# Mixture-of-experts routing by rank sums, with the weights in the gathered rows and the residual additions on VectorE

**Profiler page.** One profiled execution on the slowest core, in us unless ns is written; L12 is line 12 of the kernel. 1 busy time (PEld: TensorE's weight loads), 2 busy tenths in 40 slices (PEclk: granted clock), 3 DMA queues, 4 the chain that ended last, 5 costly groups with the idle time before them and its releaser, 6 DMA issues.

```text
span 402.9 us, 9860 instructions
## 1 busy us (share of the span) xinstructions
PE 341.8 (85%) x2990; PEld 231.9 (58%) x2990; DVE 280.8 (70%) x836; ACT 198.0 (49%) x415; POOL 209.6 (52%) x278
## 2 busy tenths in 40 slices
PE   7499899999999999999999999919799976777850
PEld 5377677777777777777753444405355655555620
DVE  5969999999999999987331999999942332323120
ACT  2667787788778777878547453433302100000000
POOL 4566556655765575565125354956633054455441
PEclk9979999999999999999999999978999988888585
DMA  7708411111111101111103601110103466666422
GB/s 168 206 2 243 117 33 31 20 32 31 32 20 32 31 19 33 31 32 34 35 27 86 191 26 45 54 52 0 52 2 120 152 164 161 159 159 154 98 26 26
DMA packets 46196, 29.57 MB, mean 73 GB/s; under 512 B 25440, under 2 KB 43152, under 8 KB 46176
## 3 DMA queue, kind: packets, MB, share of 16 engines
q1 hardware_dynamic: 43104, 25.12, 22.9%
q0 software_dynamic: 3072, 4.20, 6.1%
HBM read 18.81 MB, written 10.49 MB: 73 GB/s over the span
## 4 chain that ended last, share of the span: by engine, by line
DVE 24%; issue 20%; PE 17%; POOL 16%; DMA 16%; ACT 3%; POOLq 1%; SPq 1%; DVEq 0%; ACTq 0%
DMA out<-YE,idx 14%; POOL QKT L387 6%; POOL rstd L377 5%; DVE OBV L1144 4%; POOL XH L366 3%; PE PS L754 3%; PE PS L810 2%; POOL KBD L225 2%; PE PS L809 2%; PE PS L743 2%; DMA pickf<-const_pick 2%; DVE OA L1134 1%; PE PS L879 1%; PE PS L688 1%; PE PS L728 1%
## 5 line engine op out<-in xcount | busy, mean ns | idle before, releaser
L366 POOL TENSOR_TENSOR XH<-XH,zero 128x128 f32<-128x128 f32 x64 | 28.0, 459 | 56.8 <-ACT XH L499 56.8
L469 POOL DMA_INDIRECT out<-YE,idx x16 | 25.3, 1582 | 50.9 <-DMA out<-YE,idx 31.3
L754 PE MATMUL PS<-ZT,WS 128*112 128x512 f32 (+1 forms) x96 | 43.5, 596 | 0.0
L377 POOL TENSOR_TENSOR rstd<-var_in,neghalf 128x3 f32<-128x3 f32 (+2 forms) x40 | 31.0, 775 | 24.0 <-DVE negmean L987 18.9
L1022 DVE TENSOR_REDUCE MX<-PS 128x16 bf16<-128x1024 f32 x32 | 38.9, 1216 | 6.4 <-PE PS L710 6.3
L632 ACT ACTIVATE SE<-PS 112x128 f32<-112x128 f32 x16 | 4.4, 277 | 71.7 <-PE PS L879 71.7
L688 PE MATMUL PS<-QKT,KBD 64*128 64x128 f32 x512 | 38.1, 289 | 0.0
L743 PE MATMUL PS<-WO,OT 128*128 128x256 f32 x128 | 36.2, 405 | 0.5 <-issue 0.5
L387 POOL TENSOR_TENSOR QKT<-rp 128x384 f32<-128x384 f32 x32 | 32.8, 1025 | 4.2 <-PE PS L696 1.8
L536 ACT ACTIVATE PT<-PS 128x1024 f32<-128x1024 f32 x32 | 32.2, 1008 | 4.0 <-PE PS L696 4.0
L688 PEld LDWEIGHTS PS<-QKT,KBD 64*128 64x128 f32 x512 | 31.9, 191 | 2.2
(11 more groups left out here) (162 smaller groups left out, 787.6 us busy)
## 6 DMA issues: line engine op xcount, KB each, us to landing
W<-w SPq DMA_DIRECT2D x16, 352.0 KB, 3.4
z_rows<-Z SPq DMA_DIRECT2D x32, 128.0 KB, 1.7
out<-OUTB SPq DMA_DIRECT2D x16, 256.0 KB, 2.2
VBD<-ctx SPq DMA_DIRECT2D x128, 8.0 KB, 2.0
X<-x SPq DMA_DIRECT2D x1, 2048.0 KB, 11.8
W<-w SPq DMA_DIRECT2D x16, 112.0 KB, 3.4
X<-x SPq DMA_DIRECT2D x1, 1024.0 KB, 6.9
W<-w SPq DMA_DIRECT2D x16, 64.0 KB, 3.6
```

What stands on the lines that cost most here:

```text
L366: pool.tensor_tensor(hs[:, :, 1 - h, :], xs[:, :, h, :], zero[:, :].unsqueeze(1).to_broadcast([P, 16, 8]), ALU.add).then_inc(swap_done, 1)
L377: pool.tensor_tensor(rstd[:, q, lo:hi], var_in[:, q, lo:hi], neghalf[:, lo:hi], ALU.pow).then_inc(rstd_done, 1)
L754: last = pe.matmul(B[bank][0:hi - lo, :], WS13[:, c, lo:hi], ZT[:, c, cols], start=(c == 0), stop=(c == 1))
```

**Timings so far.**

| what | us |
|---|---|
| median of 3 runs (lowest to highest) | 405.0 (404.0 to 405.95) |
| the profiled execution: time, span of the trace | 405.61, 402.9 |
| TensorE busy 216.5 to 246.7, 246.7 to 262.6, 262.6 to 292.1 us | 29.98, 15.90, 18.10 |
| VectorE busy in the same three stretches | 25.73, 15.52, 29.11 |
| TensorE granted clock in the same three stretches | 1.00, 1.00, 0.88 |
| GpSimd busy from 216.5 to 292.1 us | 44.9 (15.27 + 11.70 + 17.94) |
| gate logits (L781), 32 products from 216.49 us | 3.64 |
| down products of block 4 (L809, L810), 275.14 to 280.06 us | 4.9 |
| from 321.7 us to the end of the span | 81.2 |

**Task.**

```python
logits = xt @ gate_w.T
scores = sqrt(softplus(logits))
_, idx = top_k(scores + gate_b, 2)            # two experts for each token
w = scores[idx] / sum(scores[idx])
pos = running count of earlier pairs of the same expert; valid = pos < 128
buf[e, pos] = xt                              # at most 128 tokens for each expert
h = silu(buf @ W1[e].T) * (buf @ W3[e].T)
y = sum over a token's two pairs of w * valid * (h @ W2[e].T)
shared = (silu(xt @ Ws1.T) * (xt @ Ws3.T)) @ Ws2.T    # for every token
x = x + y + shared                            # xt is layernorm(x)
```

**Modification.** Places are found by rank. The hot masks are kept for each of the two choices (`HOT`) and, summed, in expert order (`ME`); a scan over the tiles and two accumulating products give every pair's place in B[5]. A comparison with a row of 0 to 127 (`iotab`) makes one one-hot row for each of 64 groups of pairs (`OH`), and 64 dispatch products of 32 columns sum tile and position into the lists. Empty slots are filled through `OHF` and `vacant`. The weights no longer go through the dispatch: they are stored as 16 extra columns of `z_rows`, so a gathered row is 272 numbers long and brings its weight. VectorE adds the residuals of all 8 blocks straight from PSUM (`res`) and makes the silu products of blocks 6 and 7 (`h`); GpSimd keeps those of blocks 0 to 5. Half of the gate logits moves into the end of the attention pipeline.

```diff
-        z_rows = nc.dram_tensor("z_rows", [TOK, D], f32).ap()
+        z_rows = nc.dram_tensor("z_rows", [TOK, D + E], f32).ap()
...
 # SyncE
-            with sp.Fori(0, BLOCKS - LATE) as n:
...
+            for m in range(BLOCKS):
                 for k in range(2):
-                    sp.wait_ge(res_done, n * 2 + (k + 1))
-                    store_res(n, k, 0, res_stored[k])
...
+                    sp.wait_ge(res_done, m * 2 + k + 1)
+                    sp.dma_start(out_v[m * 2 + k, :, :, :], OUTB[:, m % 2, k, :]...).then_inc(res_stored[m % 2], 16)
+                if m == 1:
+                    sp.wait_ge(weighed, 1)
+                    sp.dma_start(z_rows...[:, :, D:D + E], WD[:, :]...).then_inc(w_stored, 16)
...
 # GpSimd
-            block_h(2, 0)
-            block_res(1, False)
-            block_h(3, 1)
-            weight_rest(0)
-            weight_rest(1)
-            block_res(2, False)
-            block_h(4, 0)
-            block_res(3, False)
-            tile_codes(0)
-            block_h(5, 1)
-            tile_codes(1)
-            block_res(4, False)
-            tile_codes(2)
-            tile_codes(3)
-            block_h(BLOCKS - 2, 0)
+            for m in range(2, BLOCKS - 2):
+                block_h(m, m % 2)
...
+            pool.wait_ge(w_stored, 16)
+            pool.wait_ge(lists_done, 1)
             for e in range(WRING):
                 gather(e)
-            gather(WRING)
...
-                if e and WRING + e < E:
-                    gather(WRING + e)
+                if e and WRING + e - 1 < E:
+                    gather(WRING + e - 1)
...
 # TensorE
             def block_down(m, q):
-                if m > BLOCKS - LATE:
-                    pe.wait_ge(late_res_done, (m - (BLOCKS - LATE)) * 2)
-                else:
-                    after(pe, dn_copied, m * 2)
+                after(pe, res_done, m * 2)
...
+            def places():
+                pe.wait_ge(mask_done, 1)
+                pe.matmul(B[5][:, :], trib[:, :], ME[:, :], start=True, stop=False)
+                pe.wait_ge(scan_done, 1)
+                pe.matmul(B[5][:, :], onesb[:, :], SE_n[:, :], start=False, stop=True)
+                pe.matmul(B[6][:, 0:E].unsqueeze(2), onesb[:, :], SE_n...[:, :, TILES - 1:TILES], start=True, stop=True).then_inc(placed, 1)
+            def fills():
+                pe.wait_ge(fill_hot, 1)
+                for e in range(E):
+                    last = pe.matmul(B[6][:, E + e:E + e + 1], OHF[:, e, :], posb[:, :], ...)
             def dispatch(c):
...
-                        last = pe.matmul(bank[:, 0:NV * 64], OA[:, c % 2, i * 2 + h, :, :]..., OBV[:, c % 2, i * 2 + h, :, :]...)
+                for g in range(c * 16, c * 16 + 16):
+                    last = pe.matmul(B[7][:, 0:2 * E], OH[:, g, :], RV[:, g, :, :]...)
...
             block_down(2, 0)
-            prefix()
+            places()
             block_gu(4)
             block_down(3, 1)
             block_gu(5)
-            dispatch(0)
+            fills()
             block_down(4, 0)
-            dispatch(1)
+            for c in range(4):
+                dispatch(c)
             block_gu(6)
-            dispatch(2)
-            dispatch(3)
             block_down(5, 1)
-            lists()
             block_gu(7)
...
+            block_down(BLOCKS - 2, 0)
             expert_t(0, 0)
-            block_down(BLOCKS - 2, 0)
             expert_gu(0, 0)
             block_down(BLOCKS - 1, 1)
 # VectorE, in its order: scores, res(0), the two best, ME, the scan, then
+            link(dve.tensor_tensor(te(WD[:, :]), te(SC[:, :]), en(ME[:, :]), ALU.mult))
...
+            dve.tensor_tensor(te(WD[:, :]), te(WD[:, :]), per_tile(wsum[:, :]), ALU.mult).then_inc(weighed, 1)
+            res(1)
+            dve.wait_ge(placed, 1)
+            link(dve.tensor_tensor(T2..., HOT..., per_rank(en(B[5][:, :])), ALU.mult))
...
+            link(dve.tensor_reduce(slot[:, :], T2..., AX.X, ALU.add))
...
+            for e in range(E):
+                ins = dve.tensor_scalar(OHF[:, e, :], iotab[:, :], fpos[:, e:e + 1], None, ALU.is_equal)
+            ins.then_inc(fill_hot, 1)
+            dve.tensor_tensor(RV[:, :, 0, :]..., HOT..., rcc("tile", TILES)..., ALU.mult)
             for c in range(4):
...
-                dve.tensor_tensor(OA[:, c % 2, :, :, :], iat..., quarter(hib, c, 16), ALU.is_equal)
...
-                dve.tensor_tensor(OBE[c % 2], ibt..., quarter(lob, c, 8), ALU.is_equal).then_inc(coded, 1)
...
-                for v in range(3):
-                    last = dve.tensor_tensor(OBV[:, c % 2, :, v, :]..., OBE[c % 2], quarter(wv[v], c, 8), ALU.mult)
-                last.then_inc(hot_done, 1)
+                for g in range(c * 16, c * 16 + 16):
+                    ins = dve.tensor_scalar(OH[:, g, :], iotab[:, :], slot[:, g:g + 1], None, ALU.is_equal)
+                ins.then_inc(hot_done, 1)
+                if c == 1:
+                    res(2)
+            dve.wait_ge(filled, 1)
+            link(dve.tensor_tensor(vacant[:, :], vacant[:, :], B[6][:, E:2 * E], ALU.mult))
+            res(3)
             dve.wait_ge(dispatched, 4)
...
+            dve.tensor_tensor(idx[:, :], sums[:, 0:E], vacant[:, :], ALU.add).then_inc(lists_done, 1)
+            res(4)
...
-            late_res(0)
-            for c, n in ((0, IA), (1, IB)):
-                dve.tensor_tensor(H[0:n, 1, c, :], GA[0:n, 1, c, :], UA[0:n, 1, c, :], ALU.mult).then_inc(late_h_done, 1)
+            h(BLOCKS - 2, 0)
+            res(BLOCKS - 3)
+            h(BLOCKS - 1, 1)
+            res(BLOCKS - 2)
             xe(0, 0)
-            late_res(1)
             he(0, 0)
-            late_res(2)
+            res(BLOCKS - 1)
```

More of the change, by code:

```diff
@@ L55, in xattn_moe_kernel @@
     WARM = (7, 3, 4)
-    LATE = 3
     WRING = 4
@@ L124, in xattn_moe_kernel @@
         W2 = keep(ff, "W2", [P, WRING, 2, D], f32)
-        XG = keep(ff, "XG", [P, WRING, D], f32)
+        XG = keep(ff, "XG", [P, WRING, D + E], f32)
         GB = keep(ff, "GB", [P, E], f32)
-        RW = [keep(ff, f"RW{i}", [P, TILES * E], f32) for i in range(7)]
-        RS = [keep(ff, f"RS{i}", [P, TILES], f32) for i in range(4)]
-        MB = keep(ff, "MB", [P, TILES * E], bf16)
+        NT = TILES * E
+        KEY, ABS, EX, LG, SR, SC, WD = (keep(ff, f"RW{i}", [P, NT], f32) for i in range(7))
@@ L130, in xattn_moe_kernel @@
+        best = keep(ff, "best", [P, TILES], f32)
+        wsum = keep(ff, "wsum", [P, TILES], f32)
+        EQ = keep(ff, "EQ", [P, NT], bf16)
+        HOT = keep(ff, "HOT", [P, 2, NT], bf16)
+        ME = keep(ff, "ME", [P, NT], bf16)
+        SE_n = keep(ff, "SE_n", [P, NT], bf16)
+        anew = keep(ff, "anew", [P, NT], f32)
         trib = keep(ff, "trib", [P, P], bf16)
         onesb = keep(ff, "onesb", [P, P], bf16)
-        cnt = keep(ff, "cnt", [P, E], f32)
-        slot_i = keep(ff, "slot_i", [P, TILES * E], i32)
@@ L134, in xattn_moe_kernel @@
[L134 to L152, removed]
+        iotab = keep(ff, "iotab", [P, P], bf16)
+        posb = keep(ff, "posb", [P, 1], bf16)
+        T2 = keep(ff, "T2", [P, 2, NT], f32)
+        slot = keep(ff, "slot", [P, 2 * TILES], f32)
+        OH = keep(ff, "OH", [P, 2 * TILES, P], bf16)
@@ L153, in xattn_moe_kernel @@
+        RV = keep(ff, "RV", [P, 2 * TILES, 2, E], bf16)
+        fpos = keep(ff, "fpos", [P, E], f32)
+        OHF = keep(ff, "OHF", [P, E, P], bf16)
+        vacant = keep(ff, "vacant", [P, E], f32)
+        sums = keep(ff, "sums", [P, 2 * E], f32)
         idx = keep(ff, "idx", [P, E], i32)
-        wslot = keep(ff, "wslot", [P, E], f32)
         XE = keep(ff, "XE", [P, 2, 2, P], f32)
@@ L238, in xattn_moe_kernel @@
         exp_done, ln_done, sqrt_done = sem("exp_done"), sem("ln_done"), sem("sqrt_done")
[L239 to L247, removed]
+        mask_done, scan_done, placed, weighed = sem("mask_done"), sem("scan_done"), sem("placed"), sem("weighed")
+        fill_hot, filled, pos_hot, hot_done, dispatched, lists_done = (
+            sem("fill_hot"), sem("filled"), sem("pos_hot"), sem("hot_done"), sem("dispatched"), sem("lists_done"))
+        gu_done, silu_done, pool_h_done, h_done, dn_done, res_done = (
+            sem("gu_done"), sem("silu_done"), sem("pool_h_done"), sem("h_done"), sem("dn_done"), sem("res_done"))
+        w_stored = sem("w_stored")
         res_stored = [sem(f"res_stored{i}") for i in range(2)]
-        late_stored = [sem(f"late_stored{i}") for i in range(LATE)]
         w_in = [sem(f"w_in{i}") for i in range(WRING)]
@@ L327, in _ @@
             out_v = out.rearrange("(n j p) c -> n p j c", j=2, p=P)
-            def store_res(n, k, slot, stored):
-                sp.dma_start(out_v[n * 2 + k, :, :, :], OUTB[:, slot, k, :].rearrange("p (j c) -> p j c", j=2)).then_inc(stored, 16)
-            with sp.Fori(0, BLOCKS - LATE) as n:
+            for m in range(BLOCKS):
                 for k in range(2):
-                    sp.wait_ge(res_done, n * 2 + (k + 1))
```

(161 more changed lines are left out.)

146 lines of the change are left out of this document (17 added, 129 removed).

**Outcome.** Change in run time: +6.0%.

The changed kernel takes 428.89 us in the median of 4 executions (425.64 to 431.43), against 404.5 us (403.4 to 405.95): a ratio of 1.0596, with a 95% interval of 1.05 to 1.0692. It is slower. In this document medians are taken over all executions of a kernel, and ratios with their intervals only over those that are not over 1.5% above its fastest. Its profiled execution took 426.78 us, with a span of 424.9 us.

A forecast was written before the change was run, and what follows sets the result against it. VectorE's routing was taken to set the order from about 222 to 292 us, with 81 us of serial scatter-adds behind. Sum: 11.4 + 5.7 + 1.8 - 6 - 6 - 1.5 - 2 - 1 = 2.4 us less, 402.5 us, range 395 to 409.

The forecast's parts named there:

- TensorE's waits: Ahead of down products on TensorE: new waits for VectorE's residual additions, 6 us at block 2, 6 at block 3, 1.5 at block 4.
- The clock behind a wait: TensorE restarting after a gap at a lower clock: about 1 us added, as at the first dispatch (3.67 against 2.35 us).
- The scatter stage: Sixteen scatter-adds at the end, each waiting for the one before: their 81 us stay, with rows 64 bytes longer to gather.
- The dispatch: Dispatch products on TensorE shrink from 320 to 32 columns: 10.7 us become say 5 us, 5.7 us saved.
- The terms for the gate logits: Half of the gate logits (3.64 us) moves ahead: 1.8 us saved.
- the first expert's copy: The first expert's copy stands behind a residual addition: 2 us added.
- The comparisons: 48 rank comparisons of 128x128 in bf16, taken at 0.13 us each, which with rank sums hold up block 3's down product.
- the forecast's way to a slower kernel: Comparisons at 0.23 us meet GpSimd's silu products: block 3 waits 5 us longer, second restart 1.3 us; 409 us; chance slower 0.28.

**Why the prediction was wrong.**

The forecast was 402.5 us, 2 us faster; measured were 428.9 us against 404.5. The main cause of the loss is where the residual additions stand in VectorE's order. A block's down product needs the two PSUM banks that the addition of the block before empties, and the change put the additions of blocks 2 and 3 behind routing work. With only these two additions moved ahead, the kernel took 408.6 us, 20.3 us less. The second cause is that one gather fewer is issued ahead: with five again ahead, and nothing else changed, it took 418.5 us, 10.4 us less. With both repaired it took 402.5 us on a chip where the kernel before took 403.8. That this is the forecast's figure is chance: about 10 us of slow products are still in its trace, which the forecast did not have.

The forecast had seen the first cause and priced the waits. Two steps of it failed: what follows a wait (1 us for the lower clock, where the slow products took 16.8 us more), and the scatter stage, which it left at 81 us and which took 90.4. Step by step:

- TensorE's waits. The forecast had seen that block 2's and block 3's down products would wait for a residual, and block 4's a little: 6 + 6 + 1.5 us. They were 1.05, 10.28 and 1.68 us, and 3.40 us came in front, since VectorE now waited for the gate bias before copying the logits. In sum 16.4 us for 13.5. The place was right and the sum nearly so, the parts less: the normalised weights, put at 245 us, were ready at 249.8, and block 2's wait was short because TensorE itself came late. With the wait for the gate bias moved back, it was 7.24 us.
- The clock behind a wait. This term failed in size. The forecast took 1 us, from one short dispatch of 16 products that had run at the lower clock. In the changed kernel, ahead of the first scatter-add, six groups of products ran at 0.50 of the clock for all or part of their length, and took 16.8 us more than at full speed. Part of it was hidden: without the first wait, and so without its slow stretch, the kernel stayed at 430.5 us, as TensorE only waited 7.24 us later on. That these products are slow because of the wait was shown by filling the 10 us wait with useless products: block 3's down product then took 4.9 us instead of 9.2.
- The scatter stage. This step failed in kind. It was expected to stay at 81 us, and grew to 90.4. The forecast looked at 64 more bytes in each row, and not at how long the row is held. A row that carries the weight is needed until the weighting at the end of its expert, so its buffer comes free later, and the change issues four gathers ahead, not five. VectorE's fixed order makes the input of the expert two further on before it weights an expert's rows, and so ties a scatter-add to a gather issued behind the scatter-add two before it; eight of the sixteen waited for that weighting, 28.0 us, where two had waited 5.0. With the weight copied out early and five gathers ahead the stage took 83.0 us, with rows as long as in the changed kernel.
- The dispatch became cheaper than forecast, 1.9 us for 5. The terms for the gate logits (1.8 us; the time to their end fell by 2.5) and for the first expert's copy (2 us; TensorE waited 1.43 us for it) were nearly right.
- The comparisons. At 0.13 us each, a figure that no row of the kernel before showed, they were set too low: 32 took 5.28 us, 0.165 each, and 7.38 us, 0.23 each, where GpSimd's product of block 4 ran at the same time. This was the forecast's way to a slower kernel, 409 us; the direction was right, but it priced a second restart at 1.3 us and left out the gathers. Leaving out most of the products that stayed with GpSimd brought 423.4 us, 5.5 us less, with intervals that touch. So this is a smaller cost, not the explanation.

Against the forecast's sum the slow products are 15.8 us more, the scatter stage 9.2 more, the waits 2.9 more and the dispatch 3.1 less. These are lengths in one trace that overlap in part, so they only come near the 26.4 us between forecast and measurement.

On the clock, the Trainium skill, page "TensorE: Matmul & The Clock Gate", Part 1, gives the same two levels, 1.2 GHz after idling and 2.4 GHz when busy. The trace agrees on the two levels and on the fall after idling; but it granted 0.50 for the whole 9.2 us of the down product behind the 10.28 us wait, with TensorE busy throughout. This page of the Trainium skill also says, for modelling, that the penalty of the ramp is under 1% of a typical kernel's span; here the 16.8 us are 4% of the span, so the measurement decides. For the comparisons, the Trainium skill, page "SBUF — State Buffer", section "SBUF: two separate sides", says that GpSimd and some kinds of VectorE operation share a pair of ports, which the one that starts first holds until it ends. That fits the longest comparison, 1.298 us beside GpSimd's product, against 0.251 at most where that product was cut to 16 columns.

What stays open: the two repairs together gained 4.3 us less than the sum of both, and how much of that is spread between executions and chips is not shown. How much of the 16.8 us of slow products lengthened the kernel was not measured by itself: with the 10 us wait filled, the four executions took 415 to 428 us. The scatter stage stayed 1.8 us above its length before the change, with the rows longer and one copy more in each round; which of them costs it was not tried. Nor was it tried to move GpSimd's products to VectorE.

**What to carry to other kernels.**

When an engine with a long serial job takes over the emptying of PSUM, every consumer of those banks waits for that job; put the emptying where the sums are complete, not where the engine happens to pause, and count a wait of TensorE with the slow products behind it (here a wait of 10.3 us brought 6 us more in the two groups of products behind it). When a buffer begins to carry one more value, ask when that value is last read: the buffer is held until then, and fewer transfers can run ahead (here four gathers for five, and a stage of 90.4 us for 81.2). Removing a wait on an engine that is not the last to be ready only moves it (here 3.4 us went and 7.24 us came).

**What the runs showed of the hardware that was not expected.**

- The lower clock lasted long while TensorE was fully busy: 9.2 us of a down product at 0.50 and 7.1 us of a gate-up at 0.75 on average. In the kernel before, the 16 dispatch products behind its 9.03 us wait took only 3.67 us for 2.35, and the down product after them ran at 1.00.
- The wait of 1.68 us ahead of block 4's down product was also followed by slow work, 8.2 us at a mean of 0.57, though the clock had been at 1.00 from 286.0 to 290.6 us. The product itself began at 1.00 and stood at 0.50 from 291.9 us on, while TensorE was working.
- 64 products of 128x128 by 32 columns in bf16 took 1.89 us together, 30 ns each, at a granted clock of 0.50, and 1.76 us at 1.00 in the kernel with the two residual additions earlier: products this short gained little from the full clock.
